# A convolution and gated-MLP kernel: the tables made on VectorE instead of GpSimd, one gather moved back, and the down factor A turned at later tiles

## The chip, the cores and the metric

The kernel runs on all 8 cores of one Trainium2 chip. Each core takes 16 of the 128 sequences and does all of the work on them; nothing passes between cores. The metric is device microseconds of the slowest core, the median of several runs. The weights and tables are the same for every core, only the input `x`, the lengths and the adapter numbers differ.

## The reference

Two residual layers on `x` of 128 x 32 x 512 (sequence, head, position), cut to what matters:

```python
# layer 0: a state-space convolution, one kernel of 512 taps for each of 32 heads
dtA = (-exp(log_A_real) + 1j * A_imag) * exp(log_dt)[:, None]
Ct  = Cc * (exp(dtA) - 1) / A
K   = 2 * einsum('hn,hnl->hl', Ct, exp(dtA[:, :, None] * arange(512))).real
y   = causal_conv(x, K) + x * D[:, None]
x   = x + y * (arange(512)[None, :] < length[:, None])[:, None, :]
# layer 1: a gated MLP, 512 -> 1376 -> 512, with an adapter of rank 16 chosen by sequence
gate = x @ W_gate.T + 0.5 * (x @ A_gate[i].T) @ B_gate[i].T
up   = x @ W_up.T   + 0.5 * (x @ A_up[i].T)   @ B_up[i].T
act  = silu(gate) * up
x    = x + act @ W_down.T + 0.5 * (act @ A_down[i].T) @ B_down[i].T
```

All of it in float32.

## The kernel before, in words

Each float32 operand of a product is split into a high and a low float16 part, and three products (high-high, low-high, high-low) are summed in PSUM. ScalarE makes the high parts (`w_high`, `xr_high`, `a_high`, `b_high`, `ad_high`), VectorE the low parts by a subtraction (`w_low` and so on). There is no scheduler: each engine runs a list written out by hand, and semaphores are the only order between lists. So a wait holds everything behind it on its own engine. The DMA queues are SP's (nearly all transfers), ScalarE's (three small stores) and GpSimd's (the gathers by adapter number).

**The tables.** The 512 taps are factored into 16 x 32: `exp(dtA*l)` for a coarse lag times the same for a fine lag. Heads go in four groups of 8 (`i` or `q` from 0 to 3). For each group there are `angles` (an angle for each of 48 lags, L1235), `turn`, `fraction` and `size` on VectorE (L477 to L489: the angle brought into one turn), `sines` on ScalarE (L771 to L777), `exponents` (L1231) with `decays` on ScalarE (L779 to L781), `second_factor` (fine decay times fine sine, L1251) and `factors` on VectorE (L541 to L551). `angles`, `exponents` and `second_factor` are on GpSimd, which multiplies nothing else but three of the four `xr_low` (L1257). `kernel_sum` (L899) on TensorE multiplies the two factors, `kernel_high` and `kernel_low` split the sum, `kernel_store` (L353) writes it to the DRAM tensor `kd`, and `strip_load` (L358) reads it back as overlapping rows, 64 partitions x 9 KB for each of the high and low part, 1.18 MB for a group.

**The input.** `xr` is `x` reversed, four loads of 64 partitions x 4 KB (L1138). The convolution wants it on both halves of the partitions, against the high strip and the low strip: `xr_high` and `xr_scaled` on ScalarE, `xr_low` on GpSimd or VectorE, and `xr_copy` on VectorE (L571), which copies both parts to the upper 64 partitions.

**The middle.** `conv(g)` (L936) waits for strip `g`; `conv_low`, `conv_add` and `x1_high`/`x1_low` turn its sums into the MLP's input for that group. The first three of the 11 MLP tiles are begun between the convolutions (`early_gate_up`, L968). Factor A of the adapter (`a_tab`, 0.5 MB for each of gate and up) and factor B (`b_tab`, 128 rows x 11 KB for each of two blocks of sequences) are gathered by GpSimd. B is split by `b_high` (L822, two instructions of 128x2752) and `b_low`, and its parts are copied by 20 SP transfers (`pair_b`, L1173) into the layout that the adapter's product wants; `pairs_ready` on TensorE waits for them before `lora_up` (L984). GpSimd gathers the down factors only when all of these copies have landed, since they use the same buffer.

**The MLP.** For tile `m` of 0 to 10: TensorE does `gate_up(m)` (L953, 24 products of 512 columns) and `lora_up(m)` (16 products, L984) into two of eight PSUM banks; ScalarE takes the SiLU (L875), VectorE multiplies (`af`, L714), ScalarE makes the high part (L878), VectorE the low part (L717); then each of them splits the weight pieces that `SPLIT_AT[m]` names. Piece 10, the last of gate and up, shares its buffer with tile 6, so its `w_high` waits for `gate_up(6)`. Before the tiles in `AD_BEFORE`, TensorE turns a third of the down factor A (`turn_ad`, L1052, float32 products with the identity), into the banks that tile `m - 2` used:

```python
            for m in range(NEARLY + 1, FT):
                if m in AD_BEFORE:
                    turn_ad(AD_BEFORE.index(m))
                if m - 2 in AD_BEFORE:
                    pe.wait_ge(s_adl, 2 * AD_BEFORE.index(m - 2) + 2)
                gate_up(m)
                lora_up(m)
```

`turn_ad(i)` first waits for `s_af` to reach `AD_BEFORE[i] - 1`, that is until VectorE has read the bank of tile `m - 2`; two tiles later `gate_up` waits until the turned factor has been read out by `ad_high` (ScalarE) and `ad_low` (VectorE, L699). These two stand in the lists of tile `m`, behind that tile's weight pieces. After tile 10 come `lora_down_in` (L1071), the down product (L1082), `lora_down_out` (L1090) and the stores.

Of the kernel before, what the change touches and what calls it, by code (L numbers as in the profile page):

```python
# [18 lines left out]
F32 = mybir.dt.float32  # L19
# [88 lines left out]
AD_BEFORE = (5, 6, 7)  # L108
# [3 lines left out]
def build(nc, small, ints, xr, xa, wall, a_tab, b_tab, ad_tab, bd_tab, out):  # L112
    ctx = ExitStack()
    with ctx:
# [22 lines left out]
        mask = sb("mask", [P, 2, KL, HQ, NB], F32)  # L137
# [26 lines left out]
        xr_raw = stage[0:CHUNK, 0:2 * XR].bitcast(F32)  # L164
# [23 lines left out]
        theta, turns, sin_t, mag = [[table(NE) for _ in range(NHG)] for _ in range(4)]  # L188
        cos_t, g1, g2 = [[table(CA) for _ in range(NHG)] for _ in range(3)]
# [55 lines left out]
        s_mag, s_exp = sem("decay_exponents_ready"), sem("decays_ready")  # L245
        s_theta, s_fac2 = sem("angles_ready"), sem("second_factors_ready")
# [4 lines left out]
        s_xrh, s_xrs, s_xrc = [sem(n) for n in ("xr_high", "xr_scaled", "xr_copied")]  # L251
        s_xrl, s_xrd = sem("xr_low"), sem("last_xr_low")
# [112 lines left out]
        def _(dve):  # L365
# [11 lines left out]
            def bc(x, m):  # L377
# [13 lines left out]
                ("c11", lambda: ts(term(c4, 1, 1), term(c4, 0, 0), -1.0, None, ALU.mult)),  # L391
            ]

            needs = {"c11": "c00"}
# [98 lines left out]
            decay_step()  # L493
            after("s1")
# [15 lines left out]
            decay_step()  # L510
            after("a2")
# [29 lines left out]
            def factors(i):  # L541
# [7 lines left out]
                op(f"g12{i}", tt(g1[i], g1[i], g2[i], ALU.add))  # L549
                after(f"g12{i}")  # L550
# [8 lines left out]
            def phases(i):  # L559
                turn(i)  # L560
                fraction(i)
                size(i)

            def xr_copy(q):

                if q < NHG - 1:
                    dve.wait_ge(s_xrl, q + 1)
                else:
                    dve.wait_ge(s_xrd, 1)
                heads = slice(q * HG, (q + 1) * HG)  # L570
                v.tensor_copy(xr_hl[CHUNK:P, :, heads].rearrange("p e h n -> p e (h n)"),  # L571
                              xr_hl[0:CHUNK, :, heads].rearrange("p e h n -> p e (h n)")).then_inc(s_xrc, 1)

            def xr_low(q):
                dve.wait_ge(s_xrh, q + 1)
                heads = slice(q * HG, (q + 1) * HG)
                v.scalar_tensor_tensor(xr_l[0:CHUNK, heads].rearrange("p h n -> p (h n)"),
                                       xr_raw[:, q * XR // NHG:(q + 1) * XR // NHG], S_X,
                                       xr_h[0:CHUNK, heads].rearrange("p h n -> p (h n)"),
                                       ALU.mult, ALU.subtract).then_inc(s_xrd, 1)  # L580
# [5 lines left out]
            xr_copy(0)  # L586
# [3 lines left out]
            factors(2)  # L590
            factors(3)
            kernel_low(2)
            xr_copy(1)
# [26 lines left out]
            def conv_add(g):  # L620

                ym = tf[:].rearrange("p q n -> p (q n)")
                flat_mask = mask[:].rearrange("p j k h b -> p (j k h b)")
# [7 lines left out]
                v.tensor_tensor(ym, ym, flat_mask, ALU.mult).then_inc(s_ym, 1)  # L631
# [12 lines left out]
            xr_low(3)  # L644
            a_low(0)
            for j in range(2):
                op(f"mask{j}", tt(mask[:, j], lenf[:].unsqueeze(1).unsqueeze(1).to_broadcast([P, KL, HQ, NB]),
                                  lpos.rearrange("p (k b) -> p k b", k=KL).unsqueeze(2).to_broadcast([P, KL, HQ, NB]),
                                  ALU.is_gt))
            after("mask1")  # L650
# [57 lines left out]
            for m in range(FT):  # L708
# [36 lines left out]
        def _(act_e):  # L745
            s = nc.scalar

            def xr_high(q):
# [3 lines left out]
                s.activation(xr_h[0:CHUNK, q * HG:(q + 1) * HG].rearrange("p h n -> p (h n)"), raw, ACT.Copy,  # L752
                             scale=S_X).then_inc(s_xrh, 1)

            def xr_scaled(q):

                raw = xr_raw[:, q * XR // NHG:(q + 1) * XR // NHG]
                act_e.wait_ge(s_xrh, q + 1)
                s.activation(raw, raw, ACT.Copy, scale=S_X).then_inc(s_xrs, 1)
# [19 lines left out]
            def decays(i):  # L779
                act_e.wait_ge(s_mag, i + 1)  # L780
# [10 lines left out]
            xr_scaled(0)  # L791
            xr_high(1)
# [16 lines left out]
            xr_high(3)  # L809
            xr_scaled(2)  # L810
            kernel_high(2)
            w_high(0)
# [3 lines left out]
            w_high(1)  # L816
            act_e.wait_ge(s_kl, 4)
            kernel_store(s, 3)

# [50 lines left out]
            for m in range(FT):  # L870
# [8 lines left out]
                for _ in SPLIT_AT[m]:  # L879
                    w_high(done)  # L880
                    done += 1
# [470 lines left out]
```

## Time and profile before

| | us |
|---|---|
| median of 3 runs | 186.5 (185.78 to 186.82) |
| the profiled execution | 186.88 |
| its span on the slowest core, 7 | 185.1 |
| spans of cores 0 to 7 | 178.4, 184.2, 178.6, 181.3, 178.6, 184.3, 177.9, 185.1 |
| busy in that span: TensorE, VectorE, ScalarE, GpSimd | 142.7, 104.9, 67.4, 28.5 |
| TensorE's mean granted clock there | 0.935 of 2.4 GHz |

The span runs from the first to the last instruction of the slowest core; the execution's own time is 1.8 us longer. Busy shares are means over very different stages: TensorE does next to nothing in the first 22 us and is the chain in the last 140.

### The profile page before, as it was taken

The numbers are of one execution on the slowest core, as the hardware profiler recorded it, in microseconds if no ns is written. First come the engines' busy times: TensorE is split into PE (matmuls) and PEld (weight loads), VectorE is DVE, ScalarE is ACT, GpSimd is POOL, SyncE is SP. The second block draws the span as 40 slices with busy tenths as digits, with TensorE's granted clock in tenths as the row PEclk, the third lists the DMA queues.
The fourth block names the chain that finished last, engine by engine and source line by source line (L and its number), as shares of the span: only waits on it lengthen the run. The fifth ranks groups of instructions, "written<-read, shape, count | busy, mean of one in ns | idle before, by whom it ended". The sixth has DMA issues, their size and how long they took to land.

```text
span 185.1 us, 3416 instructions; the slowest of 8 cores (177.9 to 185.1 us)
## 1 busy us (share of the span) xinstructions
PE 142.7 (77%) x1449; PEld 103.1 (56%) x1449; DVE 104.9 (57%) x192; ACT 67.4 (36%) x101; POOL 28.5 (15%) x33
## 2 busy tenths in 40 slices
PE   0000193694999998869955999679999999999994
PEld 0000192593999997825525565424445864554893
DVE  3898989867886798390667304572758410020400
ACT  3258282915193430450566131751574400010000
POOL 2797644600000000004800000000000000000000
PEclk9999999669699999978996699979999999999999
DMA  4999957579999999997897404163010000000230
GB/s 73 188 313 373 292 181 214 110 149 210 208 226 277 197 203 207 219 213 228 262 307 282 113 0 115 18 212 113 3 54 4 0 4 0 0 0 0 78 124 28
DMA packets 7502, 26.83 MB, mean 145 GB/s; under 512 B 1336, under 2 KB 1984, under 8 KB 6720
## 3 DMA queue, kind: packets, MB, share of 16 engines
q1 hardware_dynamic: 6160, 20.25, 45.5%
q0 software_dynamic: 1184, 6.32, 9.8%
q8 instruction: 11, 0.18, 0.4%
q10 hardware_dynamic: 144, 0.05, 0.2%
q14 instruction: 3, 0.02, 0.1%
HBM read 21.97 MB, written 1.13 MB: 125 GB/s over the span
## 4 chain that ended last, share of the span: by engine, by line
PE 64%; DVE 15%; DMA 9%; ACT 5%; issue 5%; SPq 1%; DVEq 0%; ACTq 0%
PE ps L953 22%; PE ps L1082 15%; PE ps L968 9%; PE ps L936 7%; DMA early<-kd 5%; PE ps L1052 3%; PE ps L1071 3%; DMA kd<-khl 2%; ACT wgu L769 2%; DMA ints_sb<-ints 2%; PE ps L984 2%; DVE chain L447 2%; DVE bp L546 2%; DVE bp L545 2%; PE ps L1090 1%
## 5 line engine op out<-in xcount | busy, mean ns | idle before, releaser
L953 PE MATMUL ps<-xs,wgu 128*128 128x512 f16 (+1 forms) x192 | 47.6, 407 | 2.5 <-DVE ad_hl L699 2.5
L953 PEld LDWEIGHTS ps<-xs,wgu 128*128 128x128 f16 (+1 forms) x192 | 19.9, 107 | 25.6 <-issue 5.5
L1082 PE MATMUL ps<-early,wd 128*128 128x512 f16 (+3 forms) x165 | 29.6, 336 | 0.0
L903 PE MATMUL ps<-bp 128*16 128x32 f32 x64 | 3.7, 230 | 26.8 <-DVE bp L551 26.8
L1082 PEld LDWEIGHTS ps<-early,wd 128*128 128x128 f16 (+1 forms) x165 | 15.9, 98 | 11.4
L598 DVE SCALAR_TENSOR_TENSOR wgu<-wraw,wgu 128x1024 f16<-128x1024 f32 (+1 forms) x11 | 13.2, 1199 | 11.6 <-ACT wgu L769 11.6
L968 PE MATMUL ps<-xs,wgu 128*128 128x128 f16 x288 | 17.1, 219 | 3.0 <-issue 3.0
L903 PEld LDWEIGHTS ps<-bp 128*16 128x16 f32 x64 | 3.1, 121 | 27.1 <-DVE bp L551 27.1
L968 PEld LDWEIGHTS ps<-xs,wgu 128*128 128x128 f16 x288 | 16.3, 98 | 3.3 <-issue 3.3
L769 ACT ACTIVATE wgu<-wraw 128x1024 f16<-128x1024 f32 (+1 forms) x11 | 11.3, 1026 | 16.3 <-PE ps L953 10.0
L936 PE MATMUL ps<-early 128*128 128x128 f16 (+1 forms) x192 | 13.6, 242 | 3.1 <-DMA early<-kd 3.1
L936 PEld LDWEIGHTS ps<-early 128*128 128x128 f16 x192 | 13.4, 162 | 3.3 <-issue 3.3
L714 DVE SCALAR_TENSOR_TENSOR early<-ps,early 128x512 f32<-128x512 f32 (+1 forms) x11 | 7.5, 685 | 11.1 <-ACT early L875 11.1
L675 DVE SCALAR_TENSOR_TENSOR tf<-ps,small_sb 128x512 f32<-128x512 f32 x2 | 1.4, 692 | 19.0 <-PE ps L1071 15.4
L878 ACT ACTIVATE early<-early 128x512 f16<-128x512 f32 (+1 forms) x11 | 6.9, 631 | 14.1 <-DVE early L714 14.1
L717 DVE TENSOR_TENSOR early<-early 128x512 f16<-128x512 f32 (+1 forms) x11 | 7.6, 692 | 7.7 <-ACT early L878 7.7
L875 ACT ACTIVATE early<-ps 128x512 f32<-128x512 f32 (+1 forms) x11 | 6.5, 589 | 14.4 <-PE ps L984 14.4
L1052 PE MATMUL ps<-small_sb,stage 128*128 128x128 f32 (+1 forms) x44 | 7.4, 335 | 4.4 <-DVE early L714 4.4
L733 DVE SCALAR_TENSOR_TENSOR xs<-ps,x 128x512 f32<-128x512 f32 (+1 forms) x5 | 2.9, 585 | 13.8 <-PE ps L1090 13.8
L1217 POOL DMA_INDIRECT stage<-ad_tab,idx x2 | 1.9, 960 | 48.7 <-DMA bp<-stage 48.5
L1052 PEld LDWEIGHTS ps<-small_sb,stage 128*128 128x128 f32 (+1 forms) x44 | 6.7, 240 | 4.5 <-DVE early L714 4.5
L984 PEld LDWEIGHTS ps<-tm,bp 96*128 96x128 f16 (+1 forms) x176 | 6.9, 101 | 2.6 <-issue 0.5
(131 smaller groups left out, 211.6 us busy)
## 6 DMA issues: line engine op xcount, KB each, us to landing
wraw<-wall SPq DMA_DIRECT2D x15, 512.0 KB, 5.5
early<-kd SPq DMA_DIRECT2D x6, 576.0 KB, 8.4
bp<-stage SPq DMA_DIRECT2D x20, 172.0 KB, 10.0
ad_hl<-kd SPq DMA_DIRECT2D x2, 576.0 KB, 11.9
stage<-xr SPq DMA_DIRECT2D x4, 256.0 KB, 6.8
x<-xa SPq DMA_DIRECT2D x4, 256.0 KB, 12.8
y<-xs SPq DMA_DIRECT2D x3, 256.0 KB, 2.3
wraw<-wall SPq DMA_DIRECT2D x1, 384.0 KB, 3.4
```

The source lines that it names most:

```text
L598: v.scalar_tensor_tensor(lo, raw_view(i), S_W, hi, ALU.mult, ALU.subtract).then_inc(s_wl, 1)
L714: v.scalar_tensor_tensor(af[rows, m % 2], ps[rows, BANKS[m % len(BANKS)][1], :], S_ACT / G_SCALE, sg[rows, m % 2], ALU.mult, ALU.mult).the ...
L717: v.tensor_tensor(act[rows, m, 1], af[rows, m % 2], act[rows, m, 0], ALU.subtract).then_inc(s_actl, 1)
L769: s.activation(hi, raw_view(i), ACT.Copy, scale=S_W).then_inc(s_wh, 1)
L878: s.activation(act[rows, m, 0], af[rows, m % 2], ACT.Copy).then_inc(s_acth, 1)
L903: mm(ps[0:CA, K_BANK[i], h:HG * CC:HG], g1[i][:, h, :], fac2[i][:, h, :], start=(h == 0), stop=False, skip_group_check=True)
L936: last = mm(y[:, k0:, hh % HQ], t, xr_hl[:, :, h, xc].rearrange("p e (k b) -> p k e b", b=NB), start=first, stop=final, skip_group_check=True)
L953: last = mm(o, wgu[:, m % NGU, we, c:c + f], xs_k[xe][:, :, k], start=(k == 0 and we == 0 and xe == 0), stop=False)
L968: last = mm(o, wgu[:, m, we, c:c + P], xs_k[xe][:, 2 * hg:2 * hg + 2, k], start=(hg == 0 and k == 0 and we == 0 and xe == 0), stop=False, ...
L984: last = mm(o, bp[0:96, j, g, m * P:m * P + f], tm[0:96, g, j].rearrange("p (h b) -> p h b", b=2), start=False, stop=(j == NPAIR - 1), ski ...
L1052: last = mm(ps[0:fsize(m), ad_bank(m), at:at + P], ad_rows[:, j, m * P:m * P + fsize(m)], eye, start=(m % 2 == 0 and j == 0), stop=(j == 1 ...
L1082: mm(ps[:, bank or DOWN_BANK[k], cols], wd[0:kf, we, w], act[0:kf, m, ae, cols], start=(m == 0 and we == 0 and ae == 0), stop=False)
```

## The change

GpSimd is left with its memsets, the row numbers and the gathers. Its `angles`, `exponents` (now one instruction for all four groups) and second factors go to VectorE's list, and so do the three `xr_low` that it had. `xr` is loaded to both partition halves by a source that is read twice, so each of the four loads is 512 KB instead of 256 KB, and `xr_copy` and `xr_scaled` go. The mask is made once, 64 columns wide and early, and read with a broadcast, which splits its product into two instructions. A is gathered first, and B only when strip 0 has landed. On ScalarE both `b_high` stand behind `x1_high(1)`. `AD_BEFORE` is (7, 8, 9) instead of (5, 6, 7), and `ad_high` and `ad_low` stand ahead of the tile's weight pieces.

```diff
-AD_BEFORE = (5, 6, 7)
+AD_BEFORE = (7, 8, 9)
...
-        xr_raw = stage[0:CHUNK, 0:2 * XR].bitcast(F32)
+        xr_raw = stage[:, 0:2 * XR].bitcast(F32)
...
+            def angles(i):
+                after("t_im")
+                op(f"angles{i}", tt(theta[i], bc(t_im[:, i * HG:(i + 1) * HG], NE),
+                                    lags.unsqueeze(1).to_broadcast([P, HG, NE]), ALU.mult))
...
+            op("exponents", tt(mag_all, bc(d_re, NE), lags.unsqueeze(1).to_broadcast([P, NH, NE]), ALU.mult))
...
+                op(f"second_factors{i}", tt(fac2[i], mag[i][:, :, FAC2], sin_t[i][:, :, FAC2], ALU.mult))
...
             factors(0)
             phases(1)
             kernel_low(0)
             phases(2)
-            xr_copy(0)
+            xr_low(0)
             factors(1)
             phases(3)
             kernel_low(1)
             factors(2)
+            xr_low(1)
+            kernel_low(2)
             factors(3)
-            kernel_low(2)
-            xr_copy(1)
...
             w_low(0)
             kernel_low(3)
-            xr_low(3)
             a_low(0)
-            for j in range(2):
-                op(f"mask{j}", tt(mask[:, j], lenf[:].unsqueeze(1).unsqueeze(1).to_broadcast([P, KL, HQ, NB]),
...
             conv_add(0)
-            xr_copy(2)
             a_low(1)
             x1_low(0)
+            xr_low(2)
             w_low(1)
             conv_add(1)
-            xr_copy(3)
+            xr_low(3)
...
+                if m in AD_BEFORE:
+                    for i in range(2):
+                        ad_low(2 * AD_BEFORE.index(m) + i)
                 for _ in SPLIT_AT[m]:
                     w_low(done)
                     done += 1
-                if m in AD_BEFORE:
-                    for i in range(2):
-                        ad_low(2 * AD_BEFORE.index(m) + i)
...
+            xr_high(1)
+            sines(1)
             kernel_high(0)
-            xr_scaled(1)
-            sines(1)
-            xr_high(2)
             sines(2)
...
             x1_high(0)
-            act_e.wait_ge(s_xrl, NHG - 1)
             conv_low(1)
-            act_e.wait_ge(s_xrd, 1)
+            x1_high(1)
+            act_e.wait_ge(s_xrl, NHG)
             b_high(0)
-            x1_high(1)
             b_high(1)
             conv_low(2)
...
-                sp.dma_start(xr_raw[:, q * n:(q + 1) * n], xr[:, q * n:(q + 1) * n]).then_inc(s_xr[q], 16)
+                src = bass.AP(xr.tensor, q * n, [[0, 2], [XR, CHUNK], [1, n]])
+                sp.dma_start(xr_raw[:, q * n:(q + 1) * n], src).then_inc(s_xr[q], 16)
...
             for i in range(2):
+                gather(a_rows[:, i], a_tab, i, s_ga[i])
+            gathers_issued()
+            pool.wait_ge(s_strip[0], 32)
+            for i in range(2):
                 gather(b_raw[i], b_tab, i, s_gb[i])
             gathers_issued()
```

**Where the lists change, in the front.** GpSimd's list from the row numbers to the last gather, before (`wd` holds the raw B, `bp` the tables and the raw A, `early` the split `xr`):

```order
L1210 TENSOR_TENSOR idx<-idx,ints_sb 128x6
L1217 DMA wd<-b_tab,idx 128x2752 x2
L1235 TENSOR_TENSOR bp<-chain,small_sb 128x384
L1231 TENSOR_TENSOR bp<-chain,small_sb 128x384 x4
L1235 TENSOR_TENSOR bp<-chain,small_sb 128x384
L1217 DMA bp<-a_tab,idx 128x1024 x2
L1251 TENSOR_TENSOR bp<-bp 128x256
L1235 TENSOR_TENSOR bp<-chain,small_sb 128x384 x2
L1257 TENSOR_TENSOR early<-stage,early 64x1024
```

and in the change:

```order
L1197 TENSOR_TENSOR idx<-idx,ints_sb 128x6
L1204 DMA bp<-a_tab,idx 128x1024 x2
L1204 DMA wd<-b_tab,idx 128x2752 x2
L1204 DMA stage<-ad_tab,idx 128x1376 x2
L1204 DMA stage<-bd_tab,idx 128x512 x4
```

Every product has left the list, and A and B have changed places. VectorE's list from the first `factors` to the first `xr` step, before:

```order
L545 TENSOR_TENSOR bp<-chain,bp 128x128
L546 TENSOR_TENSOR bp<-chain,bp 128x128
L549 TENSOR_TENSOR bp<-bp 128x128
L551 TENSOR_TENSOR bp<-bp 128x128
L479 TENSOR_SCALAR bp<-bp 128x8x16
...
L556 SCALAR_TENSOR_TENSOR khl<-ps,khl 16x256
...
L571 COPY early<-early 64x2x1024
```

and in the change:

```order
L553 TENSOR_TENSOR bp<-chain,bp 128x128
L554 TENSOR_TENSOR bp<-chain,bp 128x128
L557 TENSOR_TENSOR bp<-bp 128x128
L558 TENSOR_TENSOR bp<-bp 128x256
L560 TENSOR_TENSOR bp<-bp 128x128
L480 TENSOR_TENSOR bp<-chain,small_sb 128x384
L485 TENSOR_SCALAR bp<-bp 128x8x16
...
L577 SCALAR_TENSOR_TENSOR early<-stage,early 128x1024
```

The second factor (L558) and the angles of the next group (L480) have come in, and the copy to the upper half has become the low part itself, on 128 partitions.

**Where the lists change, in the MLP.** TensorE's list from `lora_up(4)` to `lora_up(7)`, before:

```order
L984 MATMUL ps<-tm,bp 128x32x2 x16
L1052 MATMUL ps<-small_sb,stage 128x128 x8
L953 MATMUL ps<-xs,wgu 128x512 x24
L984 MATMUL ps<-tm,bp 128x32x2 x16
L1052 MATMUL ps<-small_sb,stage 128x128 x8
L953 MATMUL ps<-xs,wgu 128x512 x24
L984 MATMUL ps<-tm,bp 128x32x2 x16
```

and in the change from `lora_up(4)` to the first turn:

```order
L970 MATMUL ps<-tm,bp 128x32x2 x16
L939 MATMUL ps<-xs,wgu 128x512 x24
L970 MATMUL ps<-tm,bp 128x32x2 x16
L939 MATMUL ps<-xs,wgu 128x512 x24
L970 MATMUL ps<-tm,bp 128x32x2 x16
L1038 MATMUL ps<-small_sb,stage 128x128 x8
L939 MATMUL ps<-xs,wgu 128x512 x24
```

Tiles 5 and 6 now come ahead of the first turn.

## Rows read from the trace of the kernel before

**Rows 1.** Spans and granted clocks of two cores.

```profile
core 6: 177.9 us, clock 0.962
core 7: 185.1 us, clock 0.935
```

**Rows 2.** The chain that ended last, core 7: start us, us, what.

```profile
32.27 4.53 DMA kd<-khl
...
37.30 8.51 DMA early<-kd
...
103.16 6.29 PE ps L953 x24
...
109.91 1.87 PE ps L1052 x16
111.78 5.19 PE ps L953 x24
...
117.06 0.85 ACT wgu L769
```

**Rows 3.** Timeline of TensorE, core 7: start us, us, what, [idle before <-releaser].

```profile
36.54 4.86 PE L936 MATMUL ps<-early 128*128 128x128 f16 x64 [0.42 <-DMA early<-kd]
...
87.16 0.40 PE L984 MATMUL ps<-tm,bp 96*128 96x64 f16 x8
...
99.38 3.78 PE L1052 MATMUL ps<-small_sb,stage 128*128 128x128 f32 x16 [4.37 <-DVE early L714]
...
121.36 7.04 PE L953 MATMUL ps<-xs,wgu 128*128 128x512 f16 x24 [2.52 <-DVE ad_hl L699]
```

**Rows 4.** Stretch of the first turn, core 7: busy of engines, PEclk, DMA share, GB/s.

```profile
99.40:103.20 3.80, 3.80 (x17) 3.64 (x18) 2.52 (x3) 2.39 (x4) 0.00 (x0) 0.50 0.46 135
```

**Rows 5.** VectorE's groups by line and form, 8 to 32 us: busy us, mean ns.

```profile
L447 DVE SCALAR_TENSOR_TENSOR chain<-chain 128x32 f32<-128x32 f32 x5 | 3.4, 684 | 0.0
L546 DVE TENSOR_TENSOR bp<-chain,bp 128x128 f32<-128x128 f32 x2 | 3.0, 1504 | 0.0
L545 DVE TENSOR_TENSOR bp<-chain,bp 128x128 f32<-128x128 f32 x2 | 2.9, 1430 | 0.1
L484 DVE SCALAR_TENSOR_TENSOR bp<-bp 128x384 f32<-128x384 f32 x4 | 2.2, 556 | 0.1
...
L571 DVE COPY early<-early 64x2048 f16<-64x2048 f16 x1 | 1.2, 1194 | 0.0
...
L529 DVE TENSOR_TENSOR chain<-chain 128x128 f32<-128x128 f32 x2 | 1.1, 540 | 0.1
...
L495 DVE SCALAR_TENSOR_TENSOR chain<-chain 128x32 f32<-128x32 f32 x1 | 0.2, 194 | 0.0
```

**Rows 6.** The same view from 32 to 40 us, where GpSimd has little left.

```profile
L577 DVE SCALAR_TENSOR_TENSOR early<-stage,early 64x1024 f16<-64x1024 f32 x1 | 1.2, 1203 | 0.0
...
L546 DVE TENSOR_TENSOR bp<-chain,bp 128x128 f32<-128x128 f32 x2 | 0.6, 278 | 0.0
```

**Rows 7.** Stretches of 3 us, core 7: busy of engines, PEclk, DMA share, GB/s.

```profile
12.00:15.00 3.00, 0.00 (x0) 0.00 (x0) 3.00 (x10) 1.10 (x3) 2.85 (x4) 1.00 1.07 434
...
36.00:39.00 3.00, 2.58 (x35) 2.51 (x35) 2.97 (x3) 1.56 (x3) 0.94 (x1) 0.50 0.41 55
39.00:42.00 3.00, 3.00 (x42) 3.00 (x41) 1.20 (x2) 0.57 (x2) 0.00 (x0) 0.76 0.82 197
42.00:45.00 3.00, 1.27 (x12) 1.08 (x10) 2.42 (x5) 2.09 (x5) 0.00 (x0) 1.00 1.06 227
```

**Rows 8.** Timeline of ScalarE, core 7: the second `b_high`.

```profile
54.18 2.48 ACT L822 ACTIVATE stage<-wd 128x2752 f16<-128x2752 f32 x1
```

**Rows 9.** Timeline of GpSimd, core 7: the first gather of the down factors.

```profile
85.40 0.98 POOL L1217 DMA_INDIRECT stage<-ad_tab,idx  x1 [48.46 <-DMA bp<-stage]
```

**Rows 10.** Timeline of VectorE, core 7: the gated products of tiles 2 and 3.

```profile
95.17 0.68 DVE L714 SCALAR_TENSOR_TENSOR early<-ps,early 128x512 f32<-128x512 f32 x1
...
98.64 0.68 DVE L714 SCALAR_TENSOR_TENSOR early<-ps,early 128x512 f32<-128x512 f32 x1
```

More of the change, by code:

```diff
@@ L136, in build @@
         stage = sb("stage", [P, 2 * 2 * 2 * FF], F16)
-        mask = sb("mask", [P, 2, KL, HQ, NB], F32)
+        mask = sb("mask", [P, KL, NB], F32)
         lenf = sb("lenf", [P, NB], F32)
@@ L188, in build @@
         theta, turns, sin_t, mag = [[table(NE) for _ in range(NHG)] for _ in range(4)]
+        mag_all = kt[:, kt0[0] - NH * NE:kt0[0]].rearrange("p (h n) -> p h n", h=NH)
         cos_t, g1, g2 = [[table(CA) for _ in range(NHG)] for _ in range(3)]
@@ L250, in build @@
         s_strip = [sem(f"strips_in{i}") for i in range(NHG)]
-        s_xrh, s_xrs, s_xrc = [sem(n) for n in ("xr_high", "xr_scaled", "xr_copied")]
-        s_xrl, s_xrd = sem("xr_low"), sem("last_xr_low")
+        s_xrh, s_xrl = sem("xr_high"), sem("xr_low")
         s_y, s_ym, s_x1, s_xh, s_xl = [sem(n) for n in ("conv_done", "conv_masked", "x1_ready", "x1_high", "x1_low")]
@@ L391, in _ @@
                 ("c11", lambda: ts(term(c4, 1, 1), term(c4, 0, 0), -1.0, None, ALU.mult)),
+                ("mask", lambda: tt(mask[:], lenf[:].unsqueeze(1).to_broadcast([P, KL, NB]),
+                                    lpos.rearrange("p (k b) -> p k b", k=KL), ALU.is_gt)),
             ]
-            needs = {"c11": "c00"}
+            needs = {"c11": "c00", "mask": "lenf"}
             def fill():
@@ L473, in _ @@
             decay_step()
+            def angles(i):
+                after("t_im")
+                op(f"angles{i}", tt(theta[i], bc(t_im[:, i * HG:(i + 1) * HG], NE),
+                                    lags.unsqueeze(1).to_broadcast([P, HG, NE]), ALU.mult))
             def turn(i):
-                dve.wait_ge(s_theta, i + 1)
+                after(f"angles{i}")
                 op(f"round_a{i}", ts(turns[i][:, :, FAC1], theta[i][:, :, FAC1], MAGIC, None, ALU.add))
@@ L493, in _ @@
             decay_step()
+            angles(0)
             after("s1")
@@ L559, in phases @@
             def phases(i):
+                angles(i)
                 turn(i)
@@ L622, in conv_add @@
                 ym = tf[:].rearrange("p q n -> p (q n)")
-                flat_mask = mask[:].rearrange("p j k h b -> p (j k h b)")
+                ym_j = ym.rearrange("p (j k h b) -> p j k h b", j=2, k=KL, h=HQ)
+                mask_h = mask[:].unsqueeze(2).to_broadcast([P, KL, HQ, NB])
                 dve.wait_ge(s_y, g + 1)
@@ L630, in conv_add @@
                 dve.wait_ge(s_ys, g + 1)
-                v.tensor_tensor(ym, ym, flat_mask, ALU.mult).then_inc(s_ym, 1)
+                for j in range(2):
+                    last = v.tensor_tensor(ym_j[:, j], ym_j[:, j], mask_h, ALU.mult)
+                last.then_inc(s_ym, 1)
                 dve.wait_ge(s_ym, g + 1)
@@ L751, in xr_high @@
                 act_e.wait_ge(s_xr[q], 16)
-                s.activation(xr_h[0:CHUNK, q * HG:(q + 1) * HG].rearrange("p h n -> p (h n)"), raw, ACT.Copy,
+                s.activation(xr_h[:, q * HG:(q + 1) * HG].rearrange("p h n -> p (h n)"), raw, ACT.Copy,
                              scale=S_X).then_inc(s_xrh, 1)
[L755 to L759, printed above, removed]
             def w_high(i):
@@ L779, in decays @@
             def decays(i):
-                act_e.wait_ge(s_mag, i + 1)
+                act_e.wait_ge(s_v, V["exponents"])
                 s.activation(mag[i], mag[i], ACT.Exp).then_inc(s_exp, 1)
@@ L790, in _ @@
             xr_high(0)
-            xr_scaled(0)
-            xr_high(1)
             act_e.wait_ge(s_v, V["turn_step"])
@@ L808, in _ @@
             kernel_store(s, 1)
-            xr_high(3)
-            xr_scaled(2)
+            w_high(0)
             kernel_high(2)
-            w_high(0)
+            xr_high(2)
             act_e.wait_ge(s_kl, 3)
@@ L815, in _ @@
             kernel_high(3)
-            w_high(1)
+            xr_high(3)
             act_e.wait_ge(s_kl, 4)
             kernel_store(s, 3)
+            w_high(1)
             def b_high(i):
@@ L878, in _ @@
                 s.activation(act[rows, m, 0], af[rows, m % 2], ACT.Copy).then_inc(s_acth, 1)
-                for _ in SPLIT_AT[m]:
-                    w_high(done)
-                    done += 1
                 if m in AD_BEFORE:
@@ L886, in _ @@
                         s.activation(ad_part(0, part), turned_ad(part), ACT.Copy, scale=S_W).then_inc(s_adh, 1)
+                for _ in SPLIT_AT[m]:
+                    w_high(done)
+                    done += 1
                 if m == 8:
@@ L919, in conv @@
             def conv(g, heads=range(HG)):
-                pe.wait_ge(s_xrc, g + 1)
+                pe.wait_ge(s_xrl, g + 1)
                 if g == 1:
```

55 lines of the change are left out of this document (4 added, 51 removed).

## The prediction

> **What bounds the kernel now.** I read first which core ends last, then the chain of waits of that core, then the timelines of the engines at the chain's turns, and last the stretches of DMA. The cores do equal work, yet core 7 takes 185.1 us and core 6 takes 177.9 [rows 1], so the time is that of the core on which most waits fall.
>
> The chain has two parts. Up to some 46 us it goes through the convolution's tables: the second kernel store is issued at 32.27 and lands 4.53 us later, the strip load behind it takes 8.51 us more [rows 2]. The store comes so late because VectorE is late. Its small instructions take many times what they need as long as GpSimd multiplies: 684 ns where the same shape takes 194, and 1504 ns where the same line takes 278 once GpSimd has little left [rows 5, 6].
>
> From the second convolution on TensorE is the chain, with two holes that are not TensorE's work. It stands 4.37 us before the first turn of the down factor, until VectorE has read a bank, and 2.52 us before `gate_up(7)`, until the turned factor is read out [rows 3]. After the first hole the clock is down: the stretch of the turn has a mean grant of 0.50, that is 1.2 GHz, its lower level [rows 4].
>
> **The MLP: turning later.** TensorE reaches the first turn at 99.38 - 4.37 = 95.01, and the turn then waits for the product of tile 3, which starts at 98.64 [rows 3, 10]. VectorE's loop over tiles advances by 98.64 - 95.17 = 3.47 us [rows 10], TensorE's by 5.19 for `gate_up` and 0.46 for `lora_up` (109.91 less 103.16 + 6.29) [rows 2], together 5.65. So VectorE is behind, but gains 2.2 us a tile. With the turn two tiles later TensorE comes to it at 95.01 + 2 x 5.65 = 106.3, and the product of tile 5 ends at 98.64 + 2 x 3.47 + 0.68 = 106.3. The wait is gone, give or take 0.2 us; tiles 5 and 6 have their own weights and banks two tiles earlier than they ask for them.
>
> The second hole has another cause. `ad_high` stands in tile 5 behind the split of piece 10, and that split waits for `gate_up(6)`: it starts at 117.06, just as those products end [rows 2]. In the new order the read-out comes first, and in tiles 7 to 9, whose pieces 13 to 16 wait for no product. It then has from the end of `lora_up(m)` to the end of `gate_up(m + 1)`, 5.65 us and more, for a chain of some 4 us.
>
> Gains, each against the same work at 2.4 GHz: the first wait 4.37; the first turn 3.78 instead of 1.87, so 1.91 [rows 2, 3]; `gate_up(5)` 6.29 instead of 5.19, so 1.10 [rows 2]; the second wait 2.52; `gate_up(7)` 7.04 instead of 5.19, so 1.85 [rows 2, 3]. Together 11.75, less 0.15 for what is left of the first wait: **11.6 us**. Nothing after it is moved, and TensorE is the chain from there to the end, so I expect all of it in the time.
>
> **The front: VectorE.** Up to the second store it loses the stretching: 5 x (684 - 194) = 2.45 us, 2 x (1504 - 278) = 2.45, 2 x (1430 - 278) = 2.30, 2 x (540 - 278) = 0.52, together 7.7 [rows 5, 6], and one copy of 1.19 [rows 5]: 8.9. It takes on four `angles` of 384 columns at 556 ns, 2.2 [rows 5]; the exponents, 1536 columns, between 1.8 (1.5 times the 1024 columns of 1203 ns) and 2.2 (four times the 384), I take 2.0 [rows 5, 6]; two second factors of 256 columns, between 0.28 and 0.56, I take 0.42 each, 0.8; and one `xr_low`, 1.2 [rows 6]: 6.2. Two smaller stretched groups (about 1 us) I set against a new wait: `kernel_high(0)` now stands behind `sines(1)` on ScalarE, so `kernel_low(0)` comes later than it could, with VectorE's list behind it. Net the stores come **2.7 us earlier**. The wider `xr` loads delay `xr_high(0)` and with it the sines, but VectorE asks for these only some 6 us after the angles; I cost that at nothing, and if the loads came 3 us late, a us of the lead would go. The mask, the removed `xr_scaled` and the split product lie beside other work.
>
> **The front: B's gather.** Before, B's 2 x 128 x 2752 x 4 bytes = 2.82 MB moved early, where nothing but loads was under way. Now GpSimd waits for strip 0. That landed at 36.54 [rows 3], so B starts at about 33.8, beside strip 1 and all that follows. What it costs there no row shows. From below: at 434 GB/s, the rate of a stretch in which B itself moved [rows 7], 6.5 us of all DMA engines. From above: at 227 GB/s, the rate of the strips [rows 7], 12.4 us. I take the lower end, since B's rows are long and the same as in that stretch.
>
> From 42 us on the DMA engines are full; before that they had 0.59 x 3 + 0.18 x 3 = 2.3 us free [rows 7]. So what queues behind B comes 6.5 - 2.7 - 2.3 = 1.5 us later than before, or 7.4 by the upper price. For the copies of B's parts there is room: the last had landed by 85.40 [rows 9] and TensorE used them at 87.16 [rows 3], 1.76 us. By the lower price this hides the 1.5; by the upper price 5.6 us are left. Strip 1 may land anywhere between 2.7 us earlier (B does not touch it) and 6.5 - 2.7 = 3.8 later (B goes first). I take it as unchanged. **The front comes out at zero**, with -2.7 and +5.6 as its ends: what VectorE gains is handed to the gather.
>
> ScalarE's list puts `b_high(0)` ahead of `conv_low(2)`, so a late B would hold up the third convolution's sums. Even at the upper price B should land by 33.8 + 12.4 + 2 = 48 (2 us for the issue), and `b_high(0)` now stands where `b_high(1)` stood, at 54.18 before [rows 8].
>
> **The sum.** 186.9 for the profiled execution, less 11.6, with nothing from the front: 175.3. That execution stood 0.4 above the median of the runs. So I forecast 175.0 us.
>
> **The rivals.** *The front's lead is kept.* B fits beside the strips, and the second convolution starts 2.7 us earlier. For it: GpSimd's and SP's transfers are different queues, and the strips alone move only 227 GB/s where 434 were seen [rows 7]. Against it: shares of 1.06 [rows 7], full engines. Time 175.0 - 2.7 = 172.3.
>
> *B takes turns with the strips.* If each DMA engine serves the two queues in turn, the copies come 5.6 us late at the upper price, TensorE waits there, and the time is 180.6. For it: the engines are full from 42 us. Against it: the quick transfer of B before. The Trainium skill, DMA: Bandwidth & Descriptors, section SWDGE vs HWDGE vs iDMA, says that an engine goes round-robin between the queues that software and hardware descriptors feed; by that rule strip 1, 8.51 us alone, would stretch for as long as B lasts, and the time would be this one. No row here shows two such queues on a strip.
>
> *The turn's wait comes back at the end.* In tiles 8 and 9 the read-out shares ScalarE and VectorE with three weight pieces and factor B of the down adapter. If `ad_low` of tile 9 is not done when TensorE comes to the adapter's down product, a wait like the second hole returns, 2.52 + 1.85 = 4.4 us: 179.3. Against it: the read-out is first in its list.
>
> *Slower than before: B comes too late for its copies.* The copies need b_high's end plus 85.40 - 56.66 = 28.7 us. To lose 11.6 and 0.9 more, `b_high` must end after 56.66 + 1.76 + 12.5 = 70.9, so B must land after 66 us, 32 us after its issue. If the gather got one turn in three beside strips and weight loads, a third of 227 GB/s, it would land at 33.8 + 37 = 71, `b_high` would end at 76, the copies land at 104.6, and the time would be 175.0 + 17.4 = 192.4. `conv_low(2)` waits behind it all the while. Against it: the whole DMA load of that stretch would have to be served first.
>
> **How the numbers follow.** The forecast (front within 2 us of zero) has 0.46, the kept lead 0.25, the turns 0.17, the returning wait 0.08, the late B 0.04. The range 171.5 to 180.0 takes in the forecast, the kept lead, the returning wait and half of the turns; it leaves out the other half (0.09), the late B (0.04) and a little below (0.05). A measurement of this kernel can tell about 0.5%, 0.9 us, from no change. All cases but the late B are faster by more than that; I give 0.94, 0.02 for an extreme of the turns that ends within 0.5%, and 0.04 for slower.
>
> **What would show it.** In the changed kernel's trace: no wait of TensorE above 0.5 us from tile 4 to the last product, a granted clock of 1.0 there and 5.65 us for each tile; VectorE's short instructions at 0.2 us throughout; the second kernel store issued near 29.6; `b_high(0)` started by ScalarE without a wait for the gather; the second convolution near 46. The prediction is wrong if the stores don't come earlier, if strip 1 or the copies miss these marks by over 3 us, or if TensorE waits in tiles 7 to 10.

## The result, and the profile after

The changed kernel takes **208.53 us** (median of 4 runs, 207.32 to 210.13) where the kernel before takes 186.14 (4 runs, 185.57 to 186.82): a ratio of 1.121, 95% interval 1.112 to 1.129. It is 22 us slower; the forecast was 175.0. Executions that show a lower granted clock on part of the chip, or take over 1.5% more than the fastest of their kernel, are left out of every median below; on the chips of e5 to e11 nearly all executions of the kernel before were such (about 197 us), so times from there stand beside one another and beside its 186 us elsewhere, without a ratio.

All eight cores are late, in spans of 199.5 to 205.5 us against 177.9 and 185.1 [rows 1]. Core 3 ends last. The stretches of its front, in the columns of [rows 7]:

```profile
5.00:10.00 5.00, 0.00 (x0) 0.00 (x0) 4.92 (x36) 0.00 (x0) 2.56 (x4) 1.00 0.51 137
10.00:15.00 5.00, 0.00 (x0) 0.00 (x0) 3.29 (x10) 0.00 (x0) 0.00 (x0) 1.00 0.49 139
15.00:20.00 5.00, 0.00 (x0) 0.00 (x0) 0.00 (x0) 0.50 (x1) 0.00 (x0) 1.00 0.13 52
20.00:25.00 5.00, 0.47 (x9) 0.47 (x10) 3.26 (x14) 4.95 (x12) 0.00 (x0) 1.00 0.13 52
25.00:30.00 5.00, 5.00 (x57) 4.82 (x54) 1.32 (x4) 1.75 (x3) 0.00 (x0) 1.00 0.13 52
30.00:35.00 5.00, 0.13 (x2) 0.00 (x0) 3.04 (x7) 2.82 (x8) 0.00 (x0) 0.94 0.13 52
```

For twenty microseconds the mean share of the 16 DMA engines is 0.13, flat: 2 / 16 = 0.125. The rate is as flat, 52 GB/s, where the kernel before had 434 in a stretch of its front [rows 7]. An eighth could also be sixteen engines, each busy an eighth of the time. The trace's records of single packets rule that out: from 16 to 34 us exactly two packets are under way for 96% of the time and three for the rest, where the kernel before has 16 to 19 from 9 to 15 us. So two engines work and fourteen have nothing. Who feeds the two shows in SyncE's queue (start us, us, what):

```profile
2.10 23.58 SPq L1125 DMA_DIRECT2D stage<-xr  x4
25.73 9.90 SPq L1128 DMA_DIRECT2D kd<-tf  x1
35.68 1.03 SPq L1120 DMA_DIRECT2D wraw<-wall  x1
36.75 2.97 SPq L1133 DMA_DIRECT2D x<-xa  x2
39.76 1.43 SPq L352 DMA_DIRECT2D kd<-khl  x1
```

Four `xr` loads of 512 KB, 2.1 MB, at 52 GB/s are 40 us. SyncE is caught in issuing the third and the fourth, and the small store of zeros behind them takes 9.90 us to issue; the first piece of weights, issued at 5.27 before, leaves at 35.68. The other engines stand still for it. The timelines of ScalarE (first row) and VectorE (the other two):

```profile
19.50 1.06 ACT L749 ACTIVATE early<-stage 128x1024 f16<-128x1024 f32 x1 [17.28 <-DMA stage<-xr]
```

```profile
10.90 1.75 DVE L518 TENSOR_TENSOR bp<-chain,small_sb 128x1536 f32<-128x1536 f32 x1
...
20.92 0.19 DVE L530 TENSOR_TENSOR chain<-chain 128x32 f32<-128x32 f32 x1 [7.59 <-ACT chain L784]
```

`xr_high(0)` stands at the head of ScalarE's list and starts at 19.50 (7.93 before), the sines behind it, VectorE behind the sines. VectorE itself does what was forecast: its 128x32 steps take 0.19 us, the exponents 1.75. The chain of waits tells the rest of the front:

```profile
3.43 12.30 SPq L1125
...
15.77 9.91 SPq L1125
...
25.73 9.90 SPq L1128
...
39.76 14.87 DMA kd<-khl
...
55.29 9.33 DMA early<-kd
```

The first kernel store, 16 KB, is issued when the queue is free, at 39.76, and lands 14.87 us later behind everything that waited with it. TensorE's timeline, against [rows 3], the first row being the first convolution (36.54 before):

```profile
64.75 4.82 PE L922 MATMUL ps<-early 128*128 128x128 f16 x64 [7.24 <-DMA early<-kd]
72.12 4.08 PE L922 MATMUL ps<-early 128*128 128x128 f16 x64 [0.67 <-issue]
...
92.98 5.03 PE L922 MATMUL ps<-early 128*128 128x128 f16 x64 [6.63 <-DMA early<-kd]
...
117.61 0.40 PE L970 MATMUL ps<-tm,bp 96*128 96x64 f16 x8
...
125.53 0.25 PE L970 MATMUL ps<-tm,bp 96*128 96x64 f16 x3 [0.32 <-issue]
126.24 0.32 PE L970 MATMUL ps<-tm,bp 96*128 96x64 f16 x5 [0.47 <-issue]
127.01 0.19 PE L970 MATMUL ps<-tm,bp 96*128 96x64 f16 x1 [0.45 <-issue]
...
138.34 2.03 PE L1038 MATMUL ps<-small_sb,stage 128*128 128x128 f32 x16
140.21 5.34 PE L939 MATMUL ps<-xs,wgu 128*128 128x512 f16 x24
...
166.33 3.88 PE L1057 MATMUL ps<-early,ad_hl 128*128 128x128 f16 x64
```

The same last row in the kernel before:

```profile
145.91 3.88 PE L1071 MATMUL ps<-early,ad_hl 128*128 128x128 f16 x64
```

The row at 117.61 answers to 87.16 in [rows 3]: 30.45 us late. From it to the last row, the first product of the down adapter, are 48.72 us; in the kernel before 145.91 - 87.16 = 58.75. So the MLP gained 10.0 us and the front lost 30.45: 20.4 in all, and the two spans differ by 205.5 - 185.1 = 20.4. On core 3 neither the turn (138.34) nor the tile behind it waits any more. Other cores keep a part of the first wait, core 6, whose span is only 0.1 us shorter, the most. Its timeline:

```profile
138.26 2.05 PE L1038 MATMUL ps<-small_sb,stage 128*128 128x128 f32 x16 [2.71 <-DVE early L711]
```

The product that the turn waits for comes late because ScalarE, and VectorE behind it, wait for a piece of weights: its load stands in that core's chain of waits with 10.74 us, from 121.06 to 131.80. VectorE's products start 3.47 us apart there, at 120.95, 124.42 and 127.89, and the next one at 134.06.

### The profile page after: what moved, and what is told of

The parts are those of the page before. It is cut to its first block, busy times and chain, and to the rows that moved or that the text cites. A ratio compares the mean times of both kernels' runs of the same rounds, so it can differ in the third digit from the quotient of the medians.

```text
span 205.5 us, 3399 instructions; the slowest of 8 cores (199.5 to 205.5 us)
## 1 busy us (share of the span) xinstructions
PE 137.6 (67%) x1449; PEld 101.0 (49%) x1449; DVE 98.0 (48%) x203; ACT 64.5 (31%) x98; POOL 12.8 (6%) x18
## 3 DMA queue, kind: packets, MB, share of 16 engines
HBM read 23.02 MB, written 1.13 MB: 118 GB/s over the span
## 4 chain that ended last, share of the span: by engine, by line
PE 53%; DMA 23%; SPq 19%; DVE 2%; issue 2%
PE ps L939 19%; DMA early<-kd 16%; PE ps L1068 14%; SPq L1125 11%; DMA kd<-khl 7%; PE ps L954 5%; SPq L1128 5%; PE ps L922 5%; PE ps L970 3%; PE ps L1038 3%; PE ps L1057 2%; SPq L1133 1%; PE ps L1010 1%; PE ps L1076 1%; DVE tm L685 1%
## 5 line engine op out<-in xcount | busy, mean ns | idle before, releaser
L939 PE MATMUL ps<-xs,wgu 128*128 128x512 f16 (+1 forms) x192 | 43.1, 379 | 0.0
L939 PEld LDWEIGHTS ps<-xs,wgu 128*128 128x128 f16 (+1 forms) x192 | 18.9, 101 | 20.4 <-issue 0.6
L954 PE MATMUL ps<-xs,wgu 128*128 128x128 f16 x288 | 17.6, 223 | 0.7 <-DVE wgu L598 0.7
L954 PEld LDWEIGHTS ps<-xs,wgu 128*128 128x128 f16 x288 | 16.9, 100 | 0.9 <-DVE wgu L598 0.9
L565 DVE SCALAR_TENSOR_TENSOR khl<-ps,khl 16x256 f16<-16x256 f32 x4 | 1.6, 410 | 19.2 <-ACT khl L776 19.2
L749 ACT ACTIVATE early<-stage 128x1024 f16<-128x1024 f32 x4 | 4.2, 1048 | 20.5 <-DMA stage<-xr 20.5
L730 DVE SCALAR_TENSOR_TENSOR xs<-ps,x 128x512 f32<-128x512 f32 (+1 forms) x5 | 2.9, 585 | 13.8 <-PE ps L1076 13.8
L970 PE MATMUL ps<-tm,bp 96*128 96x64 f16 (+1 forms) x176 | 7.5, 194 | 1.7 <-issue 1.2
```

The source lines that it names most:

```text
L939: last = mm(o, wgu[:, m % NGU, we, c:c + f], xs_k[xe][:, :, k], start=(k == 0 and we == 0 and xe == 0), stop=False)
L954: last = mm(o, wgu[:, m, we, c:c + P], xs_k[xe][:, 2 * hg:2 * hg + 2, k], start=(hg == 0 and k == 0 and we == 0 and xe == 0), stop=False, ...
L970: last = mm(o, bp[0:96, j, g, m * P:m * P + f], tm[0:96, g, j].rearrange("p (h b) -> p h b", b=2), start=False, stop=(j == NPAIR - 1), ski ...
```

## The experiments

The theory after the first look, **spread**: each `xr` load is handed to 2 of 16 DMA engines because the outermost step of its source is the repeat of 2. The Trainium skill, DMA: Bandwidth & Descriptors, section Why a DMA increments its semaphore by 16 and not by 1, states such a rule: the engines are as many, up to 16, as divide the slowest dimension that isn't 1 on both sides of the transfer. The trace agrees: a 2 outermost, a share of 0.13, two packets at a time. Rivals: the second reading of 1 MB itself (**bytes**), the products on VectorE, and the late gather of B.

**e1_two_loads.** The changed kernel, each load in two, no repeat in the pattern:

```diff
-                act_e.wait_ge(s_xr[q], 16)
+                act_e.wait_ge(s_xr[q], 32)
...
-                src = bass.AP(xr.tensor, q * n, [[0, 2], [XR, CHUNK], [1, n]])
-                sp.dma_start(xr_raw[:, q * n:(q + 1) * n], src).then_inc(s_xr[q], 16)
+                for r0 in (0, CHUNK):
+                    sp.dma_start(xr_raw[r0:r0 + CHUNK, q * n:(q + 1) * n], xr[:, q * n:(q + 1) * n]).then_inc(s_xr[q], 16)
```

> The changed kernel with one edit: each of the four loads of xr to both partition halves is written as two loads of 64 partitions from the same 64 rows, so the same 2.1 MB move and the same rows are read twice. Theory (spread): in the changed kernel the source pattern's outermost dimension is the 2 of the repetition and only 2 of 16 DMA engines carry each load (DMA share 0.13 and 52 GB/s from 15 to 35 us), SP's queue stands behind them for 36 us. Then this edit alone brings the time to 173 to 178 us, the first xr_high starts at 8 to 11 us instead of 19.5, and the DMA share between 5 and 15 us is over 0.9. Rival (bytes): the added megabyte or the second reading of the same rows costs it; then 203 to 209 us. Rival (products): VectorE's new work costs it; then over 200 us as well. Rival (late gather of B): then over 195 us, with TensorE waiting for the third strip and for the copies.

Measured: 182.7 us (before 186.5 on that chip; ratio 0.982, 0.971 to 0.993). 25.8 us come back with the bytes unchanged, so neither the bytes nor VectorE's products cost them. From 10 to 15 us the DMA share is 1.00, and SyncE issues the eight loads in 5.14 us. The kernel is still 5 to 10 us above the 173 to 178 that was expected, and its chain names B (start us, us, what):

```profile
20.60 1.47 DMA kd<-khl
...
22.65 8.57 DMA early<-kd
...
32.00 1.52 POOL wd L1204
...
33.82 27.55 DMA wd<-b_tab,idx
...
61.39 2.50 ACT stage L810
...
78.61 14.56 DMA bp<-stage
```

The store lands at once, strip 0 at 31.2, B is gathered from 32.00 and the second half takes **27.55 us** to land; `b_high(1)` follows at 61.39, the copies of B's parts end at 93.2. The strips asked for beside B pay as well. SyncE's queue and TensorE's convolutions:

```profile
22.15 10.53 SPq L357 DMA_DIRECT2D early<-kd  x4
32.73 1.80 SPq L357 DMA_DIRECT2D ad_hl<-kd  x2
```

```profile
41.97 4.71 PE L922 MATMUL ps<-early 128*128 128x128 f16 x64 [2.66 <-DMA early<-kd]
...
54.35 5.01 PE L922 MATMUL ps<-early,ad_hl 128*128 128x128 f16 x64 [4.98 <-DMA ad_hl<-kd]
...
67.27 5.02 PE L922 MATMUL ps<-early 128*128 128x128 f16 x64 [4.96 <-DMA early<-kd]
```

Strip 2 (`ad_hl`) is asked for at 32.73 and TensorE has it at 54.35. Its two loads take 18.2 us to land (median), 11.9 in the kernel before; B's two halves take 24.8, 13.8 before. The third and the fourth convolution wait 5 us each; for the copies of B's parts TensorE waits 1.13. The changed kernel has the same: there the last strip's load, asked for at 70.14 behind B's gather at 65.39, takes 22.70 us in the chain of waits.

**e5_split_2 and e6_split_4.** The direct test of the spread, without a repeat: the eight loads of e1_two_loads, while `xr` lies in the input in G blocks of rows with a row of padding behind each, so that the pattern keeps an outermost dimension of G (2, then 4; here 2):

```diff
+                src = bass.AP(xr.tensor, q * n, [[(CHUNK // 2 + 1) * XR, 2], [XR, CHUNK // 2], [1, n]])
                 for r0 in (0, CHUNK):
-                    sp.dma_start(xr_raw[r0:r0 + CHUNK, q * n:(q + 1) * n], xr[:, q * n:(q + 1) * n]).then_inc(s_xr[q], 16)
+                    sp.dma_start(xr_raw[r0:r0 + CHUNK, q * n:(q + 1) * n], src).then_inc(s_xr[q], 16)
...
+        xr = np.pad(xr.reshape(2, CHUNK // 2, -1), ((0, 0), (0, 1), (0, 0))).reshape(CHUNK + 2, -1)
```

> The same eight loads of x_r as e1_two_loads (64 rows of 4 KB each, the same bytes and the same queue), but the rows lie in the input in two blocks of 32 with a row of padding between them, so the source pattern's outermost dimension is 2 and can't be merged away. Spread theory (a load's work is handed to as many DMA engines as the outermost dimensions of both its patterns share as a divisor): 2 of 16 engines again, 0.13 DMA share and about 52 GB/s while the loads run, some 5 us for each of the eight, the first xr_high near 12 to 14 us or later, strip 0 past 60 us, and a time of 203 to 212 us. Bytes theory (that x_r is now read twice is what costs): the same bytes as e1_two_loads, so 181 to 187 us, with the DMA share over 0.8 in the first 10 us. Theory of one long load per quarter (a 128-row load is slower than two of 64): 181 to 187 us too.

> As e5_split_2 with four blocks of 16 rows, so the outermost dimension is 4. Spread theory: 4 of 16 engines, a DMA share of 0.25 and about 105 GB/s while x_r comes, 2.1 MB in about 20 us instead of 40; the stretch of 0.13 ends 18 to 20 us earlier than in the changed kernel, and the time falls between: 185 to 196 us. Bytes theory and the theory of one long load: 181 to 187 us with a DMA share over 0.8, as e1_two_loads.

Measured: 210.7 and 189.69 us (one run each). In the same columns as above, first G = 2, then G = 4:

```profile
20.00:25.00 5.00, 0.00 (x0) 0.00 (x0) 1.44 (x7) 3.02 (x7) 0.00 (x0) 1.00 0.13 52
```

```profile
15.00:16.00 1.00, 0.00 (x0) 0.00 (x0) 0.89 (x4) 0.98 (x2) 0.00 (x0) 1.00 0.26 102
16.00:17.00 1.00, 0.00 (x0) 0.00 (x0) 0.49 (x2) 0.99 (x2) 0.00 (x0) 1.00 0.26 98
```

Two and four sixteenths of the engines, 25 to 26 GB/s an engine in each; from 15 to 17 us four packets are under way for 92% of the time with G = 4. With e1_two_loads that is a series for the same bytes in the same number of loads: 210.7, 189.7, 182.7 us. The spread theory stands; bytes is out, and so is the length of the loads.

**e2_late_turn_only, e9_late_turn_5 and e3_front_only.** The two halves of the change apart. The first two are one kernel, before with the late turn alone (`AD_BEFORE = (7, 8, 9)`, the read-out ahead of the pieces):

```diff
-AD_BEFORE = (5, 6, 7)
+AD_BEFORE = (7, 8, 9)
...
+                if m in AD_BEFORE:
+                    for i in range(2):
+                        ad_low(2 * AD_BEFORE.index(m) + i)
                 for _ in SPLIT_AT[m]:
                     w_low(done)
                     done += 1
...
```

e3_front_only is e1_two_loads with that undone: the mended front, the early turn.

> The kernel before with the MLP part of the change alone: AD_BEFORE = (7, 8, 9), and the read-out of the turned factor ahead of the tile's weight pieces on ScalarE and VectorE. Theory: the two holes before the first turn and before gate_up(7) go, with the slow clock behind them, 11.6 us; 173.5 to 176 us, no wait of TensorE over 0.5 us from tile 4 on. Rival (the wait comes back at the adapter's down product or at tile 9): 178 to 181 us. Rival (no effect, the time is set by the weight pieces): 185 to 187 us.

> The front part of the change alone, with the loads of xr written as two each, and the turn of the down factor before tiles 5, 6 and 7 as in the kernel before. Theory (front even: VectorE's lead of 2.7 us is handed to the gather of B): 184 to 188 us. Rival (lead kept): 181 to 184 us. Rival (B takes turns with the strips and its copies come late): 188 to 193 us.

> The kernel of e2_late_turn_only again (the kernel before, with the down factor of A turned ahead of tiles 7, 8 and 9 and read out ahead of the weight pieces; front as before), in more rounds and beside e4_b_early's kernel, since its first answer left no interval. Theory that the whole gain is the turn's (11.6 us in the forecast, 10 in e1 against e3): 174 to 176 us, 10 to 12 under the kernel before, and below the version with the new front. Theory that the front, mended, gives a part: 177 to 181 here, and above that version.

Measured: e2 from 176.05 to 181.62 us (four runs, too far apart for a verdict), e9 **176.61** (4 of 6 runs), e3 193.32 (ratio 1.033, 1.021 to 1.044), above what its first two theories allowed and just past the third, in which B's copies come late: on core 1, the slowest, TensorE waits 2.83 us for them. The late turn is worth 186.5 - 176.6 = 9.9 us on the old front and 193.3 - 182.7 = 10.6 on the mended one, 1 to 2 us under the 11.6 of the forecast. Single cores of e9 show both the whole gain and what takes from it. TensorE's `gate_up(4)` and first down product on core 0, the core with the shortest span, 167.1 us:

```profile
82.71 5.35 PE L953 MATMUL ps<-xs,wgu 128*128 128x512 f16 x24
...
127.84 3.88 PE L1071 MATMUL ps<-early,ad_hl 128*128 128x128 f16 x64
```

That is 45.13 us, and core 1 takes the same. In the kernel before, `gate_up(4)` starts at 89.19 on core 7 and the down product at 145.91, 56.72 us, 11.6 more (54.98 to 56.54 on its other cores). The same stretch on core 7 of e9, with a span of 176.8 us the last, takes 50.24 us (87.36 to 137.60). Its timeline, and that of core 3 of the kernel before:

```profile
92.47 0.38 PE L953 MATMUL ps<-xs,wgu 128*128 128x512 f16 x1 [0.63 <-issue]
94.22 0.38 PE L953 MATMUL ps<-xs,wgu 128*128 128x512 f16 x1 [1.38 <-issue]
95.84 1.01 PE L953 MATMUL ps<-xs,wgu 128*128 128x512 f16 x2 [1.25 <-issue]
```

```profile
92.66 0.26 PE L984 MATMUL ps<-tm,bp 96*128 96x64 f16 x3 [0.46 <-issue]
93.40 0.28 PE L984 MATMUL ps<-tm,bp 96*128 96x64 f16 x4 [0.49 <-issue]
94.17 0.25 PE L984 MATMUL ps<-tm,bp 96*128 96x64 f16 x3 [0.49 <-issue]
96.85 3.56 PE L1052 MATMUL ps<-small_sb,stage 128*128 128x128 f32 x16 [2.43 <-DVE early L714]
```

Both kernels have gaps in tile 4 that no semaphore explains. Before, they cost little: core 3 with three of them waits 2.43 us ahead of the turn, core 7 with none waits 4.37 [rows 3]. With that wait gone, what is lost there (3.26 us on core 7 of e9, whose execution took 178.57, 2 us over the median) goes into the time, and the time is that of the slowest of eight cores. Cores without gaps lose in the other way, by the wait for VectorE that a late piece of weights leaves: 2.46 us on core 4 of e9. How much of the missing 1 to 2 us is due to each was not measured.

**e4_b_early and e10_b_early_5.** e1_two_loads with B gathered right behind A (the same kernel twice, on two chips):

```diff
-            gathers_issued()
-            pool.wait_ge(s_strip[0], 32)
```

> As the kernel with two loads for each part of xr, but the gather of B follows that of A at once instead of waiting for strip 0. If B beside the strips costs the front its lead: 2 to 4 us below the kernel with two loads. If B's transfer fits beside the strips: the same within 1 us. If B early delays xr and the tables (5.9 MB before 25 us instead of 3.1): 1 to 3 us above it, with the first xr_high after 10 us.

> The kernel of e4_b_early again, in more rounds and beside e9_late_turn_5: the mended front with B gathered right behind A, and the late turn. Theory that the whole gain is the turn's, and that the new front costs a little by x_r's second megabyte ahead of strip 0 (conv(0) at 41.99 instead of 36.54): 176.5 to 179 us, 2 to 4 over e9_late_turn_5. Theory that the front, mended, gives a part: under e9_late_turn_5 by 1 us or more.

Measured: 177.89 us (ratio 0.953, 0.944 to 0.963) and 177.84 (176.67 to 179.24). The late gather cost 4.9 us, more than any of the three theories expected; the first, B beside the strips, is right in kind. In e4 nothing waits for B's copies, in e10 the slowest core waits 2.08 us. Beside e9 (176.61, same chip) the mended front is 1.2 us slower, inside the spread of either: no difference that could be told from none, where both theories expected one. It is faster than both kernels of the case. Its chain has a new piece, the first store's 16 KB behind the loads:

```profile
20.27 12.04 DMA kd<-khl
...
32.89 8.97 DMA early<-kd
```

**e7_store_on_act and e8_store_on_act_x_late.** Is that store held up by its queue or by full engines? e4_b_early with `kernel_store(0)` issued by ScalarE (shown), and that with the two early `x_load` and a weight piece behind strip 0:

```diff
             kernel_high(0)
+            act_e.wait_ge(s_kl, 1)
+            kernel_store(s, 0)
             sines(2)
...
-            kernel_store(sp, 0)
```

> e4_b_early with kernel_store(0) issued by ScalarE right after kernel_high(0) instead of by SyncE. In e4_b_early that store waited 12.04 us (20.27 to 32.39) for a few KB. Queue theory (it stood behind the 512 KB loads of its own queue): from ScalarE's queue, which is empty then, it lands in 2 to 5 us, strip 0 is asked for near 25, conv(0) starts at 34 to 37 instead of 41.99, and the time is 172 to 175 us. Bandwidth theory (the DMA engines are full at 381 and 307 GB/s, whatever the queue): the store lands past 29, conv(0) starts past 39.5 and the time stays at 176.5 to 179.

> e7_store_on_act, and the two early x_load (512 KB or more each) and the second piece of the weights are issued behind strip 0's loads instead of ahead of them. Bandwidth theory: with less in front the store lands by 25 to 28 whatever its queue, conv(0) starts at 35 to 38, time 172 to 175 us, better than e7_store_on_act by 2 us or more. Queue theory: the store was free already in e7_store_on_act, so conv(0) starts within 1 us of it and the time is within 1 us of it.

Measured: 178.76 us (177.0 to 179.0) and 176.86 (176.51 and 177.2). The first is the bandwidth theory's time, the second neither's. The store lands in 6.58 and 6.51 us, between the theories, against 12.04 in e4 and 10.56 in e10: its own queue cost 4 to 5.5 us of that. But e7 gains nothing by it: strip 0's load takes 12.98 us instead of 8.97, and `conv(0)` starts at 40.46, between e4's 41.99 and e10's 40.13. In e8 it starts at 37.38, but then TensorE waits 3.85 us for strip 1, and the second convolution starts at 47.89, where e7 has 47.84 and e10 47.68. The DMA engines are full (shares of 0.91 to 1.08 from 30 to 50 us in both), and the order of the transfers only chooses who waits.

**e11_b_behind_store.** e1_two_loads with B released by the first store instead of by strip 0:

```diff
-            pool.wait_ge(s_strip[0], 32)
+            pool.wait_ge(s_kw[0], 16)
```

> e1_two_loads with B's gathers released by the first kernel's store (s_kw[0]) instead of by strip 0's landing: they are issued near 22 to 24 instead of 32.00, still behind A and behind x_r. If the 5.8 us between e1_two_loads and e4_b_early are the lateness of B (its copies at the end of the chain), this gives most of them back: b_high(1) at 50 to 54 instead of 61.39, strip 0 asked for at 22 and landed by 33 to 37 beside B, time 175 to 179 us. If B beside the strips is what costs, whenever it is, strip 0 lands past 38, conv(0) starts past 38 and the time is 179 to 184.

Measured: 177.25 us (177.04 to 177.57, 3 of 8 runs), as the first theory has it. On core 7 (granted clock 0.951) B is issued at 23.64, 8.4 us earlier than in e1_two_loads, and 5.5 us are back, but not by the copies alone: `b_high(1)` ends at 60.84 instead of 63.89, where 50 to 54 was expected, since ScalarE comes to the pair only at 55.95. TensorE doesn't wait for strips 2 and 3, nor for the copies, and the fourth convolution starts at 60.99 instead of 67.27. So B's lateness costs chiefly by the strips that it stretches. `conv(0)` starts at 33.60, and the second convolution at 47.15 all the same, after a wait of 6.99 us for strip 1.

## Why the prediction was wrong

- **The step that failed** is in the part on VectorE: "The wider `xr` loads delay `xr_high(0)` ... I cost that at nothing, and if the loads came 3 us late, a us of the lead would go." It took the loads to be wider and nothing else. What they cost is set by how many engines carry them: 2.1 MB at 52 GB/s, where a stretch of the front before had 434 [rows 7], 40 us of transfer, with SyncE's queue shut behind them until 35.7. By e1_two_loads that is 208.5 - 182.7 = 25.8 us. No row of the kernel before shows a load on two engines, and none of the rivals named it; the 0.04 for slower stood for B alone.
- **B's gather** was mis-sized too. I took 6.5 us of all engines, 12.4 at most, and had B land by 48 and ScalarE not wait for it. Beside the strips 29.4 us pass from its issue at 32.00 to its landing at 61.4 (e1_two_loads), and ScalarE waits 3.77 and 4.80 us for its halves; gathered earlier, the 5 us are not lost (e4, e11). The rival in which B takes turns with the strips was the right mechanism (it allowed 180.6, e1_two_loads took 182.7), with the wrong strips: strip 1, asked for at 31.60, just ahead of B, kept a lead of 4 us (its convolution at 41.97 instead of 45.95), and strips 2 and 3 were stretched. The Trainium skill, DMA: Bandwidth & Descriptors, section SWDGE vs HWDGE vs iDMA, has the engines go round the queues; these runs agree with it in that both B (24.8 us a half, 13.8 before) and strip 2 (18.2 us a load, 11.9 before) took longer side by side.
- **VectorE** was right in kind and short in size: the second kernel store left at 26.89 in e4_b_early instead of 32.27 [rows 2], 5.4 us earlier and not 2.7. Which of its terms was short was not taken apart.
- **The front at zero** does not hold with B late, the case that was forecast: e1_two_loads takes 6.1 us more than e9 with the old front (182.7 against 176.6), just past the upper end of +5.6. With B early it holds within 1.2 us, and that is luck, since VectorE's gain is twice what I took. It goes into the transfers: `xr`'s second megabyte and B stand ahead of the strips, and the second convolution starts at 47 to 49, as against 45.95 in the chain before, wherever the first one starts.
- **The MLP** was right in place and in mechanism: the second hole is gone, and so is the slow turn; the turn and the tile behind it run at 2.03 and 5.34 us. From the row at 87.16 on it is 10.0 us shorter in the changed kernel (47.56 us in e4_b_early, 11.2 shorter) against 11.6, and the whole 11.6 where a core has neither gap nor wait (cores 0 and 1 of e9, against core 7 before). In the time only 9.9 to 10.6 arrived. The forecast let VectorE advance by 3.47 us a tile throughout; where a piece of weights comes late it does not, and up to 2.71 us of the first hole are left. And the wait that was removed had been hiding gaps of TensorE.

From kernel to kernel: 186.5, less 9.9 for the turn, 1.2 more for the mended front (not to be told from zero), 4.9 for B's lateness and 25.8 for the two engines, make 208.5. Each step is the difference of two neighbours (e9, e10, e1_two_loads, the change), so this is a count and no test of the parts; that the turn is worth about the same on either front, 9.9 and 10.6, is one.

## What to carry to other kernels

Price a transfer by the pattern that is issued, not by its bytes: read the outermost dimension on both sides, and when a repeat of 2 stands there, let the repeat be two transfers. In a trace, a DMA share that stands still at a simple fraction of 16 is the sign. And before a wait is counted as gained in full, look at what it has been hiding, on every core: the time gets the gain less the gaps, or the next late transfer, of the core that ends last.

## What was not expected of the hardware

- A load whose outermost dimension is 2 ran on 2 of 16 DMA engines, one of 4 on 4, at 25 to 26 GB/s an engine; the queue that issues such loads stood still for up to 12.30 us on one of them, and a 16 KB store behind them took 14.87.
- Over e4, e7, e8, e10 and e11 the first convolution's start moved by 8.4 us (33.60 to 41.99) with the second's staying within 47.15 to 49.20 and the time within 176.9 to 178.8.
- The `issue` gaps of TensorE around tile 4 (three of about 0.5 us, or up to 1.38 each) come on some cores and not on others, in every kernel here. Their cause was not tested and stays open.
